# Layer norm statistics of two rows in one instruction, and products of constants on TensorE while routing runs alone and ahead of the first expert tile

## The diff under test

Statistics in pairs, and products of constants.

One BATCH_NORM_STATS2 reads two rows interleaved, element by element: its even elements are one row and its odd elements the other, so the six numbers are the count, mean and sum of squared deviations of each row. The aggregate instructions and the wait between them and the statistics fall away; the variance is multiplied by 1/128 in the instruction that adds epsilon. This is done in all three places (groups, routing, and both norms of the last block).

On TensorE, in each turn of the first block from turn 18 on, five products of fp16 constants (128 x 128 by 128 x 512) are issued behind the logits and five behind the selection product, into a PSUM bank that is no longer used; 20 more are issued at the start of the expert block, into a bank that is not used yet.

```diff
+        def keep_busy(dst, n):
+            for _ in range(n):
+                nc.tensor.matmul(dst, ch[:, CH_1:CH_1 + P], ch[:, 0:W], start=True, stop=True)
+        def two_rows(dst, src):
+            return nc.vector.bn_stats(dst.rearrange("p r s -> p (r s)"), src.rearrange("p r d -> p d r"))
...
                             last.then_inc(lg_done, 1)
+                        if t >= NGB + 2:
+                            if t == NGB + 2:
+                                pe.wait_ge(ch_loaded, 16)
+                                pe.wait_ge(ht_ready, 2 * NGB)
+                            keep_busy(p_h[0][:, :], 5)
...
                                              start=True, stop=True).then_inc(sel_done, 1)
+                        if t >= NGB + 2:
+                            keep_busy(p_h[0][:, :], 5)
...
-                            for k in range(R):
-                                last = nc.vector.bn_stats(st[p][:, k, :], xg[p][:, k, :])
+                            for k in range(0, R, 2):
+                                last = two_rows(st[p][:, k:k + 2, :], xg[p][:, k:k + 2, :])
                             last.then_inc(stat_s, 1)
                             dve.wait_ge(stat_s, t + 1)
-                            for k in range(R):
-                                last = nc.vector.bn_aggr(mv[p][:, k, :], st[p][:, k, :])
-                            last.then_inc(mv_s, 1)
-                            dve.wait_ge(mv_s, t + 1)
-                            nc.vector.tensor_scalar(pre[p][:, 0:R], mv[p][:, :, 1], 1e-5, None, ALU.add)
+                            nc.vector.tensor_scalar(pre[p][:, 0:R], st[p][:, :, 2], 1.0 / D, 1e-5, ALU.mult, ALU.add)
...
-                        if second:
-                            dve.wait_ge(gstat_s, b + 1)
-                            averages(range(R))
...
+                    keep_busy(p_yo[:, :, :].rearrange("p r d -> p (r d)"), 20)
                     transpose_x(0, 0, 0)
...
-                        def averages(n, k):
-                            dve.wait_ge(ln[k], 2 * n + 1)
-                            dve.sem_inc(passed, 1)
-                            for r in range(R):
-                                last = nc.vector.bn_aggr(mv[k][:, r, :], st[k][:, r, :])
+                        def stats(n, k):
+                            for r in range(0, R, 2):
+                                last = two_rows(st[k][:, r:r + 2, :], xtok[:, R * n + r:R * n + r + 2, :])
                             last.then_inc(ln[k], 1)
...
-                        if aggregate:
-                            averages(b, 1)
```

More of the change, by code:

```diff
@@ L223, in build @@
             wb = alloc(ctx, "wb", [P, NGB])
-            st = [alloc(ctx, f"st{p}", [P, R, 6]) for p in range(2)]
-            mv = [alloc(ctx, f"mv{p}", [P, R, 2]) for p in range(2)]
+            st = [alloc(ctx, f"st{p}", [P, R, 3]) for p in range(2)]
             pre = [alloc(ctx, f"pre{p}", [P, 2 * R]) for p in range(2)]
@@ L244, in build @@
             tv = [alloc(ctx, f"tv{k}", [P, RG]) for k in range(3)]
-            gst = alloc(ctx, "gst", [P, RG, 6])
-            gmv = [alloc(ctx, f"gmv{p}", [P, RG, 2]) for p in range(2)]
+            gst = [alloc(ctx, f"gst{p}", [P, RG, 3]) for p in range(2)]
             gpre = [alloc(ctx, f"gpre{p}", [P, RG]) for p in range(2)]
@@ L637, in stats @@
                             for k in ks:
[L638 to L643, removed]
+                                last = two_rows(gst[u][:, k:k + 2, :], xtok[:, RG * b + k:RG * b + k + 2, :])
                             return last
@@ L682, in _ @@
                             dve.wait_ge(x1_ready, b + 1)
-                            stats(range(2))
+                            stats((0,))
                         if search:
@@ L687, in _ @@
                         if second:
-                            stats(range(2, 5))
+                            stats((2,))
                         if search:
@@ L692, in _ @@
                         if second:
-                            stats(range(5, RG)).then_inc(gstat_s, 1)
+                            stats((4, 6)).then_inc(gstat_s, 1)
                         if search:
@@ L715, in _ @@
                             dve.wait_ge(dinv_s, 4 * t + 3)
-                            nc.vector.scalar_tensor_tensor(xsb[p][:, :], mv[p][:, :, 0], -1.0, dsc[p][:, :],
+                            nc.vector.scalar_tensor_tensor(xsb[p][:, :], st[p][:, :, 1], -1.0, dsc[p][:, :],
                                                            ALU.mult, ALU.mult).then_inc(xsb_ready, 1)
@@ L729, in _ @@
                             step(largest(tv[2], wd))
-                        if second:
-                            averages(range(R, RG)).then_inc(gmv_s, 1)
-                        if search:
                             m0 = mask[0][:, RG * c:RG * c + RG, :]
@@ L737, in _ @@
                         if second:
-                            dve.wait_ge(gmv_s, b + 1)
-                            nc.vector.tensor_scalar(gpre[u][:, :], gmv[u][:, :, 1], 1e-5, None, ALU.add)\
+                            dve.wait_ge(gstat_s, b + 1)
+                            nc.vector.tensor_scalar(gpre[u][:, :], gst[u][:, :, 2], 1.0 / D, 1e-5, ALU.mult, ALU.add)\
                               .then_inc(gpre_ready, 1)
@@ L774, in _ @@
                             dve.wait_ge(groot_done, b + 1)
-                            nc.vector.scalar_tensor_tensor(gnb[u][:, :], gmv[u][:, :, 0], -1.0, groot[u][:, :],
+                            nc.vector.scalar_tensor_tensor(gnb[u][:, :], gst[u][:, :, 1], -1.0, groot[u][:, :],
                                                            ALU.mult, ALU.mult).then_inc(gnb_ready, 1)
@@ L1312, in build @@
             idx = [alloc(ctx, f"idx{p}", [P, 2, R], I32) for p in range(2)]
-            st = [alloc(ctx, f"st_l{k}", [P, R, 6]) for k in range(2)]
-            mv = [alloc(ctx, f"mv_l{k}", [P, R, 2]) for k in range(2)]
+            st = [alloc(ctx, f"st_l{k}", [P, R, 3]) for k in range(2)]
             pre = [alloc(ctx, f"pre_l{k}", [P, R]) for k in range(2)]
@@ L1685, in choice @@
                                 ins.then_inc(x2_ready, 1)
[L1687 to L1690, removed]
-                        def averages(n, k):
-                            dve.wait_ge(ln[k], 2 * n + 1)
-                            dve.sem_inc(passed, 1)
-                            for r in range(R):
-                                last = nc.vector.bn_aggr(mv[k][:, r, :], st[k][:, r, :])
+                        def stats(n, k):
+                            for r in range(0, R, 2):
+                                last = two_rows(st[k][:, r:r + 2, :], xtok[:, R * n + r:R * n + r + 2, :])
                             last.then_inc(ln[k], 1)
                         def variance(n, k):
-                            dve.wait_ge(ln[k], 2 * n + 2)
-                            nc.vector.tensor_scalar(pre[k][:, :], mv[k][:, :, 1], 1e-5, None, ALU.add)\
+                            dve.wait_ge(ln[k], n + 1)
+                            nc.vector.tensor_scalar(pre[k][:, :], st[k][:, :, 2], 1.0 / D, 1e-5, ALU.mult, ALU.add)\
                               .then_inc(pre_ready[k], 1)
@@ L1710, in body @@
                             dve.sem_inc(passed, 1)
-                            for r in range(R):
-                                stats(j - 1, 0, r)
+                            stats(j - 1, 0)
                         if hidden:
@@ L1716, in body @@
                               .then_inc(x4l_ready, 1)
-                        if norm:
-                            averages(j - 1, 0)
                         if hidden:
@@ L1744, in body @@
                             dve.wait_ge(rd_s, 2 * j - 1)
-                            nc.vector.scalar_tensor_tensor(nbm[:, :], mv[0][:, :, 0], -1.0, rd[:, :],
+                            nc.vector.scalar_tensor_tensor(nbm[:, :], st[0][:, :, 1], -1.0, rd[:, :],
                                                            ALU.mult, ALU.mult).then_inc(rd_s, 1)
@@ L1758, in body @@
                             dve.sem_inc(passed, 1)
-                            for r in range(R):
-                                stats(b, 1, r)
+                            stats(b, 1)
                         if hidden:
@@ L1806, in body @@
                             dve.wait_ge(root_done[1], j - 1)
-                            nc.vector.scalar_tensor_tensor(nb[1][:, :], mv[1][:, :, 0], -1.0, root[1][:, :],
+                            nc.vector.scalar_tensor_tensor(nb[1][:, :], st[1][:, :, 1], -1.0, root[1][:, :],
                                                            ALU.mult, ALU.mult).then_inc(nb_ready[1], 1)
```

## What the kernel has to compute

```python
def _layernorm(x, eps=1e-05):
    m = jnp.mean(x, axis=-1, keepdims=True)
    ...                                   # (x - m) / sqrt(var + eps)
x = x + L0_gnn(_layernorm(x), adj, ...)   # 5 groups of 5 to 25 nodes, two convolutions each, fused into the first 25 nodes
x = x + L0_ffn(_layernorm(x), ...)        # 8 experts 128 -> 512 -> 128, each token goes to its top 2
x = x + L1_gnn(_layernorm(x), adj, ...)   # relu(D^-1/2 (A + I) D^-1/2 (x W + b))
x = x + L1_ffn(_layernorm(x), ...)        # shared MLP of 3 layers + 4 experts 128 -> 128 -> 64 -> 128, top 2
```

## Where the time went without the edit

| | |
|---|---|
| time, median of 3 runs | 1278.19 us (1273.29 to 1280.92) |
| the profiled execution | 1271.83 us, span 1269.9 us |
| busy TensorE / VectorE / ScalarE / GpSimd | 1143.7 / 1100.3 / 956.5 / 787.6 us |
| last block, 940 to 1100 us | TensorE busy 157.07 of 160, VectorE 144.10, granted clock 1.00 |
| granted TensorE clock, 143 to 175 us | 1.00 |
| 175 to 190 / 190 to 222 / 222 to 286 us | 0.75 / 0.61 / 0.50 |
| 286 to 302 / after 302 us | 0.82 / 1.00 (a stretch from 700 to 845 us: 0.86) |
| start to start of 512-column expert products | 0.43 us up to 291.3 us, 0.23 us from 291.7 us on |
| VectorE, L1688 / L1696 (statistics / aggregate, last block) | 256 each, 55.6 / 24.5 us busy |
| VectorE, L638 / L643 (routing), L658 / L662 (groups) | 128 each, 28.6 / 11.5 us; 64 each, 13.8 / 6.1 us |
| VectorE, L1633: reduction with a strided read of 1024 elements, 256 results | 1868 ns |
| VectorE, L1000: reduction of 1024 elements, 128 results | 1220 ns |

### One profiled run, no edit

How to read it: one execution, slowest core, us unless ns; L and a number is a source line. 1 busy time by engine, 2 the same in 40 slices (tenths; PEclk the granted TensorE clock), 3 DMA queues, 4 the chain that set the end, 5 groups by cost and what they waited for, 6 DMA issues and landing times. The chain is left out here.

```text
span 1269.9 us, 21701 instructions
## 1 busy us (share of the span) xinstructions
PE 1143.7 (90%) x6346; PEld 852.7 (67%) x6346; DVE 1100.3 (87%) x3887; ACT 956.5 (75%) x1885; POOL 787.6 (62%) x749
## 2 busy tenths in 40 slices
PE   6889988449999999999999952899999999999998
PEld 4667756227888887888888742566666666666665
DVE  4779989877999999999999974889989989989975
ACT  3547766438999999999999952777777777777774
POOL 3346556627777767777777727766667666666620
PEclk9999986559999999999999985999999999999999
DMA  5679765502333333333223631222222322222310
GB/s 195 197 217 296 218 192 153 189 16 67 83 84 82 82 83 84 82 83 84 80 77 84 79 69 49 73 67 70 71 69 73 84 70 67 71 72 69 81 35 25
DMA packets 136473, 124.57 MB, mean 98 GB/s; under 512 B 14591, under 2 KB 116067, under 8 KB 135204
## 3 DMA queue, kind: packets, MB, share of 16 engines
q1 hardware_dynamic: 119075, 87.77, 22.7%
q0 software_dynamic: 17280, 35.42, 12.8%
HBM read 83.64 MB, written 39.50 MB: 97 GB/s over the span
## 5 line engine op out<-in xcount | busy, mean ns | idle before, releaser
L1119 POOL DMA_INDIRECT exg<-xln_scratch,eidx x284 | 308.4, 1086 | 124.1 <-issue 68.2
L1414 POOL DMA_INDIRECT yg<-expert_rows_scratch,idx x256 | 253.5, 990 | 96.3 <-issue 72.8
L1140 ACT ACTIVATE ehr<-p_eh,bc 128x512 f32<-128x512 f32 x284 | 195.3, 688 | 16.7 <-DVE ehl L1260 7.6
L1260 DVE TENSOR_TENSOR ehl<-ehr,ehh 128x512 fp32r<-128x512 f32 x284 | 192.2, 685 | 14.5 <-ACT ehh L1143 12.0
L1143 ACT ACTIVATE ehh<-ehr 128x512 fp32r<-128x512 f32 x284 | 179.7, 633 | 9.0
L1421 POOL TENSOR_TENSOR root_l<-pre_l,mhalf 128x4 f32<-128x4 f32 x64 | 66.5, 1039 | 96.7 <-DVE pre_l L1701 96.0
L1176 PE MATMUL p_eh<-exh,wh 128*128 128x512 f32 x284 | 124.8, 440 | 0.8 <-ACT exh L1134 0.8
L1188 PE MATMUL p_ey<-ehl,wh 128*128 128x512 f32 x284 | 112.8, 397 | 0.0
L1177 PE MATMUL p_eh<-exh,wl 128*128 128x512 f32 x284 | 112.3, 396 | 0.0
L1180 PE MATMUL p_eh<-exl,wh 128*128 128x512 f32 x284 | 112.2, 395 | 0.0
L1185 PE MATMUL p_ey<-ehh,wh 128*128 128x512 f32 x284 | 112.1, 395 | 0.1
(11 more groups left out here) (234 smaller groups left out, 2984.1 us busy)
## 6 DMA issues: line engine op xcount, KB each, us to landing
expert_rows_scratch<-eyo SPq DMA_DIRECT2D x71, 256.0 KB, 2.3
xtok<-in_x_tok SPq DMA_DIRECT2D x8, 1024.0 KB, 6.3
an<-in_a_t SPq DMA_DIRECT2D x16, 512.0 KB, 4.7
xln_scratch<-xl SPq DMA_DIRECT2D x16, 512.0 KB, 4.6
at<-in_a_t SPq DMA_DIRECT2D x32, 256.0 KB, 3.0
out<-outx SPq DMA_DIRECT2D x32, 256.0 KB, 2.6
wj<-in_w_grp SPq DMA_DIRECT2D x16, 321.0 KB, 4.9
exg<-xln_scratch,eidx POOLq DMA_INDIRECT x284
```

The source lines that it names most:

```text
L1119: pool.indirect_dma_start(out=xg[p][:, k, :], out_offset=None, in_=xln_d, in_offset=bass.IndirectOffsetOnAxis(ap=idx[p][:, k:k + 1], axis=0))\
L1140: nc.scalar.activation(hr[c % 2][:, :], p_h[c][:, :], ACT.Relu, bias=bc[p][:, c:c + 1])\
L1260: nc.vector.tensor_tensor(hl[:, c, :], hr[c % 2][:, :], hh[:, c, :].bitcast(F32), ALU.subtract)\
L1414: pool.indirect_dma_start(out=yg[p][:, c, k, :], out_offset=None, in_=y_d, in_offset=bass.IndirectOffsetOnAxis(ap=idx[p][:, c, k:k + 1], a ...
```

## On the chip

Faster: a run takes 1.2% less time than it did.

The kernel took 1261.98 us (1259.26 to 1262.52, 4 runs) against 1276.68 us (1273.29 to 1280.92, 4 runs) before; the ratio is 0.9877, 95% interval 0.9856 to 0.9899. The profiled execution took 1261.98 us, span 1260.2 us. The profiled execution of before, 1271.83 us, was faster than all the timed ones, so the two traces differ by less, 9.7 us, than the medians, 14.7 us.

A forecast was written before the change was run, and what follows sets the result against it. Prediction: TensorE's own work bounds the last block once its stop for VectorE nearly closes. Gains of 14 (last block) + 5 (groups and routing) + 1 (routing alone) + 3 (first expert tile) = 23 us gave 1255 us, range 1244 to 1267 us.

The forecast's parts named there:

- the main term: Last block: the stop of TensorE for rc nearly closes, about 0.5 us over some 29 turns, 14 us.
- Last block, 14 us predicted: Last block: without the wait for VectorE, TensorE's own work bounds; about 0.5 us over some 29 turns.
- the other norm's saving gives nothing: Last block: the saving in the other norm lies ahead of a VectorE wait for TensorE, so no gain.
- leaving out the aggregates nearly closes the stop: Last block: aggregates gone saves about 0.45 us; pairing another 0.15 us or nothing; the stop nearly closes either way.
- the 1.8 ns that a strided reduction had suggested: Last block: at 1.8 ns an element the longer paired statistics save nothing; at one element a step, 0.15 us.
- Turns with groups and routing, 5 us predicted: First block: VectorE loses 1.1 to 1.7 us a turn; 1 us counted over five such turns.
- TensorE is nearly as full: First block, turns with groups and routing: TensorE nearly as full as VectorE's 15.69 of 16 us, so 1 us counted.
- Routing alone, 1 us predicted: First block, routing-only turns: about 7 us with the clock held against a mean near 7.3 us; 1 us in all.
- with the clock held: First block, routing-only turns: clock stays up, ten products of 0.23 us fill 2.3 us, about 7 us a turn.
- the prediction's way to the other side: Routing turns: clock falls despite products, ten at 0.43 us add 4.3 us to about seven turns; about 1289 us; slower 0.05.
- First expert tile, 3 us predicted: Start of expert block: twenty products fit the 11 us gather wait; some 17 products then run in 0.23, not 0.43 us.

## Afterwards

### Why the prediction had the direction and the main term right, and a time 7 us too short

**The main cause.** The gain is the end of a stop of TensorE in the last block: its products on rc waited for VectorE, whose chain ran through the layer norm of the same turn. With pairs in the last block alone the kernel took 1262.44 us against 1277.95 us, ratio 0.9879; the full change had 0.9877. The engines' waits for rc fell from 22.7 us to 0.7 us (1.2 us in the full change; waits of products and weight loads, which overlap), and the block from its first to its last item took 434 us instead of 446.3 us.

**Last block, 14 us predicted: right.** 12.0 us came in the 31 steady turns (0.39 us each, not 0.5 us) and 3.1 us more while the pipeline fills, which the sum had left out: from the last expert tile to the first item 67.5 us instead of 70.6 us. So the mechanism was right; that 14 us came so near to 15.1 us is in part luck, since a turn gained less than was counted and the filling was not counted at all. That the other norm's saving gives nothing agrees with the trace: VectorE's wait for TensorE's p_ta, which lies behind that norm, grew from 18.3 to 28.8 us. No run changed one norm alone. The prediction held that leaving out the aggregates nearly closes the stop whatever a strided read costs. That holds for three quarters: with the aggregates left out and single-row statistics kept, the waits for rc fell to 8.1 us and the block to 437.0 us; the pairing gave the other 3 us. The strided read showed no price: 421 ns for 256 elements against 280 ns for 128 in a row, 1.10 ns for each further element, not the 1.8 ns that a strided reduction had suggested, and no more than the 1.19 ns of a reduction in a row (1220 ns for 1024). The Trainium skill (VectorE: DVE Perf Modes, section on Mode 1×) says that fp32 and unusual strides run in the plain mode, one result a cycle; the 1.10 ns do not speak against it, but no row here shows VectorE's cycle.

**Turns with groups and routing, 5 us predicted: half by the traces.** The prediction took 1 us off each of five turns. By the last selection product ahead of the added products 2.5 us were gained (167.80 to 165.27 us); four executions without pairs in this block reached it at 167.59 to 168.76 us, four with them at 165.27 to 166.35 us. By the medians it may be all of the 5 us: pairs everywhere without products took 1256.94 us, pairs in the last block alone 1262.44 us, with intervals that overlap. VectorE fell from 15.69 to 13.18 busy us in 16, but TensorE rose to 16.00, and turns that already took 10.43 us before take 10.43 us after. "TensorE is nearly as full" was the right remark; the count of 1 us a turn ignored it.

**Routing alone, 1 us predicted: nothing, and a loss in the profiled execution.** The prediction set turns of 7 us with a held clock against a mean near 7.3 us. The step that failed is "with the clock held". TensorE was busy nine tenths of 175 to 206 us, and yet the granted clock was 0.76 to 0.80; three turns took 8.5 to 10.1 us, and from the last selection product ahead of the added products (at 165.27 us) to the ranking block it took 71.4 us instead of 64.4 us. In this execution the prediction's way to the other side, a clock that falls in spite of the products, happened in part. The mean was read too long as well: the six turns from 171.79 to 213.76 us of the trace before take 7.0 us on the mean. Where the clock was held (the kernel without the twenty products of the expert block, clock 1.00), a turn took 6.85 us, and that stretch 65.0 us: inside the 64.4 to 67.8 us of five executions without routing products, with their mix of turns near 5.5 us and of 8 us and more. The ten products and a later end of the block (8.3 us from the last logits to the ranking instead of 7.5 us) take up most of what the faster logits and selection give back. With the old statistics the products alone gave 1277.89 us against 1277.95 us, and one run of ten at 1290.39 us.

**First expert tile, 3 us predicted: 0.3 us.** The twenty products do fit into the wait for the gather, and they do raise the clock: the first tile's transposes took 0.66 us instead of 1.11 us. But behind the first tile stands the gather of the second: TensorE came to it earlier, waited 2.09 us instead of 0.96 us, the clock had fallen again by then, and the third tile started 13.49 us after the first instead of 13.82 us (pairs and the expert products alone, against pairs without products). The Trainium skill (TensorE: Matmul & The Clock Gate, Part 1) knows two levels, 1.2 and 2.4 GHz, with 426.7 and 215.7 ns from product to product of 512 columns. The 0.43 us here agree with the first; the 0.23 us lie a little above the second.

**What stays open.** Pairs without products took 1256.94 us, ratio 0.9836 (0.9812 to 0.9860), and the full change 0.9877 (0.9856 to 0.9899). By these medians the products cost 5 us, but the intervals overlap; with the routing products alone the ratio was 0.9841, with the expert products alone 0.9857, and the old statistics showed no cost at all. Only the twenty products of the expert block, which the trace shows as free, stand between 0.9841 and 0.9877, so the spread of the clock between executions may make as much. No run showed a gain from the products; whether they cost 0 or 5 us is open, and so is why the clock fell in one execution and not in another.

### What to carry to other kernels

Read the gain of a shorter VectorE chain from the one wait that it ends, and stop counting where the engine behind the wait is full: here 0.4 us a turn, whatever VectorE saved beyond that. Filler work for TensorE's clock stands in the engine's own order: here ten products took 2.3 us of a turn of 6.85 us even at the high level, so set their time against what the clock gives back. And a faster first tile is worth little (0.33 us here) if the next thing it meets is a transfer that has not landed. A single profile of a stretch in which the clock changes back and forth is no price: here one such stretch took 64.4 to 67.8 us in five executions without added products, and 65.0 to 71.4 us in three with them.

### What was not expected of the hardware

The granted clock fell although TensorE was kept busy: 13.44 of 15 us and 14.52 of 16 us, at 0.76 and 0.80, in one execution, and 13.02 of 15 us at 1.00 in another with the same routing products and the same pairs. A product takes longer at the low level, so part of the first shares follows from the clock itself; but in the 8 us ahead of the fall both executions ran the same products at the high level (171.03 to 179.20 us, 171.47 to 179.49 us), and then the same selection product took 1.85 us in one and 1.07 us in the other. None of the rows read here shows what parted them. And interleaving two rows for one statistic shows no price in VectorE's reads: 1.10 ns for each further element.
